# Split stores and moved transfers in a one-core attention and expert block

**Trace summary.** The page is one execution under the profiler, slowest core; times in us unless marked ns, Lnnn a source line. Parts: engine busy times, 40 slices in busy tenths (PEclk is TensorE's granted clock), DMA queues, the critical chain, the costliest instruction groups (busy, mean ns, idle before and its releaser), DMA issues.

```text
span 1535.5 us, 21281 instructions
## 1 busy us (share of the span) xinstructions
PE 1456.0 (95%) x7160; PEld 913.3 (59%) x7160; DVE 977.7 (64%) x1850; ACT 785.2 (51%) x1430; POOL 1153.0 (75%) x655
## 2 busy tenths in 40 slices
PE   6999999899999998999999899999999999999997
PEld 5755556566655665666555566666655566565376
DVE  5756666566565666666566557676646677775574
ACT  3454655555455545555545445455544556555332
POOL 0376879788897778877879678888878899899411
PEclk9999999999999999999999899999999999999999
DMA  6354635565334433346532534243454122220001
GB/s 207 104 156 141 218 107 180 149 214 157 113 119 157 135 99 91 97 145 200 152 110 62 180 104 127 61 124 119 152 159 149 32 50 63 50 63 22 22 1 55
DMA packets 81851, 178.34 MB, mean 116 GB/s; under 512 B 19392, under 2 KB 26576, under 8 KB 80080
## 3 DMA queue, kind: packets, MB, share of 16 engines
q1 hardware_dynamic: 70240, 133.46, 30.7%
q10 hardware_dynamic: 11168, 42.47, 7.6%
q0 software_dynamic: 336, 1.07, 0.3%
HBM read 119.30 MB, written 56.88 MB: 115 GB/s over the span
## 4 chain that ended last, share of the span: by engine, by line
PE 80%; DVE 7%; issue 4%; DMA 4%; POOL 2%; ACT 1%; SPq 1%; ACTq 0%; POOLq 0%; DVEq 0%
PE w L689 24%; PE pv L848 14%; PE sc L836 13%; PE mx L826 13%; PE w L733 5%; DVE mxc L1147 3%; PE mx L800 3%; POOL Psum L592 2%; PE mx L689 1%; PE mx L760 1%; DMA stack<-qk_parts 1%; PE w L741 1%; DMA wqk_s<-wqk_parts 1%; PE sc L689 1%; DMA den_parts<-spread_s 1%
## 5 line engine op out<-in xcount | busy, mean ns | idle before, releaser
L1147 DVE TENSOR_REDUCE mxc<-mx 128x1 f32<-128x512 f32 x1024 | 683.3, 686 | 429.0 <-PE mx L826 426.2
L992 ACT ACTIVATE P<-sc 128x512 f32<-128x512 f32 x1024 | 603.3, 598 | 513.9 <-PE sc L836 488.2
L592 POOL TENSOR_TENSOR Psum<-Psum,P 128x1024 f32<-128x1024 f32 x290 | 683.8, 2384 | 33.6 <-ACT P L992 31.8
L836 PE MATMUL sc<-stack 98*128 98x512 f32 x1024 | 463.8, 455 | 8.2 <-ACT P L992 7.0
L826 PE MATMUL mx<-stack 96*128 96x512 f32 x1024 | 409.9, 405 | 15.6 <-DMA stack<-qk_parts 5.1
L836 PEld LDWEIGHTS sc<-stack 98*128 98x128 f32 x1024 | 194.7, 190 | 101.3 <-issue 38.4
L826 PEld LDWEIGHTS mx<-stack 96*128 96x128 f32 x1024 | 196.6, 192 | 96.0 <-issue 28.1
L848 PE MATMUL pv<-P,V 128*32 128x512 f32 x2048 | 252.0, 610 | 0.0
L589 POOL TENSOR_TENSOR Psum<-P 128x1024 f32<-128x1024 f32 x50 | 118.6, 2388 | 125.4 <-ACT P L992 91.5
L689 PE MATMUL w<-xT_s,wqk_s 128*128 128x512 f32 x504 | 163.7, 415 | 21.5 <-DVE xT_s L1163 13.8
L848 PEld LDWEIGHTS pv<-P,V 128*32 128x32 f32 x2048 | 56.9, 111 | 131.5 <-issue 109.3
(11 more groups left out here) (172 smaller groups left out, 1220.9 us busy)
## 6 DMA issues: line engine op xcount, KB each, us to landing
stack<-qk_parts SPq DMA_DIRECT2D x186, 256.0 KB, 4.5
qk_parts<-split SPq DMA_DIRECT2D x56, 512.0 KB, 3.4
wqk_s<-wqk_parts SPq DMA_DIRECT2D x40, 512.0 KB, 4.4
den_s<-den_parts SPq DMA_DIRECT2D x124, 64.0 KB, 2.0
r_f<-x ACTq DMA_DIRECT2D x3, 2048.0 KB, 9.8
wide<-a_parts ACTq DMA_DIRECT2D x3, 2048.0 KB, 9.4
out<-r_f SPq DMA_DIRECT2D x12, 512.0 KB, 3.4
xT_s_f<-xT ACTq DMA_DIRECT2D x5, 1024.0 KB, 7.4
```

Of the source, the lines that this page charges most:

```text
L592: pool.tensor_tensor(sums(s)[:, i, :], sums(s)[:, i, :], P[:, unit % NP, :], ALU.add).then_inc(add_done, 1)
L836: pe.matmul(sc[c][:, :], stack(s, i)[0:KS, 0, 128 * kb:128 * kb + 128], stack(s, i)[0:KS, 1, 512 * c:512 * c + 512], start=True, stop=True ...
L992: act.activation(P[:, unit % NP, 512 * c:512 * c + 512], sc[c][:, :], ACT.Exp).then_inc(exp_done, 1)
L1147: dve.tensor_reduce(mxc[:, q % 2, at:at + 1], BANK["max", g][:, :], AX.X, ALU.max).then_inc(mx_done, 1)
```

**Old kernel.**

| what | value |
|---|---|
| median of three runs | 1537.07 us (1535.35 to 1539.03) |
| the profiled execution's own time | 1537.44 us |
| its span | 1535.5 us |
| TensorE matmul busy | 1456.0 us (95%) |
| GpSimd busy | 1153.0 us (75%) |
| VectorE busy | 977.7 us (64%) |
| ScalarE busy | 785.2 us (51%) |
| moved by the transfers | 178.34 MB, mean 116 GB/s |
| x's parts stored, 2048 KB twice | issued at 468.3 and 843.0 us, 6.3 us to landing at the shortest, 10.5 at the longest |
| A's parts stored, 2048 KB | issued at 258.6 us, 7.3 us |
| x's parts read again, 2048 KB twice | issued at 740.4 and 1114.9 us, 10.4 us |
| weight slices read, 512 KB, 40 times | median 4.4 us |

**Computes.**

```
x  : 4 x 1024 x 512 float32, 16 heads of 32
xq, xk, xv = x @ wq.T, x @ wk.T, x @ wv.T
probs = softmax(einsum('bqhd,bkhd->bhqk', xq, xk))        # no scale
x = layernorm(x + (einsum('bhqk,bkhd->bqhd', probs, xv)) @ wo.T)
logits = x @ Wr.T + br                                     # 8 experts of rank 64
h = einsum('nd,erd->ner', x, A); y = einsum('ner,eor->neo', h, B) / 64
out = layernorm(x + y[argmax(logits)] * max(softmax(logits)))
```

**Patch.** Both `tail` slots and places of issue change. The parts of A, B and x are stored in four transfers each, at halves of their own, and what waits for them counts four times as many. Stores of a quarter of x come eight halves after its high part. The low parts of x's second turn are made three halves apart where they were two apart. x's parts are read again 7 halves ahead of the batch, not 4; the residuals are asked for at half 12, not 6. The chunks of a batch's last slot end at half 24, and those of the next slot begin at half 6. The last slot of every batch counts as a `tail`, with two adds fewer on GpSimd and eight matmuls more for its denominators. `den_at` gives half 6 to slots 13, 21 and 29 (before: 3, 3 and 11) and half 3 to slots 16 and 24 (before: 6). At the start, x's second half is issued once the first has landed.

```diff
@@ -122,7 +122,7 @@
             for n, pieces in enumerate(spread(outputs[6 + first:] + expert_pieces(batch - 1, fill), [1] * 5)):
                 PLAN[at + 2 + n] = pieces
             if not final:
-                TO[at + 7], FROM[at + PAIRS] = 27, 8
+                TO[at + 7], FROM[at + PAIRS] = 24, 6
             PLAN[at + 7] = tiles("part", 0, 0, 6) if final else qks(batch + 1, 14, 2) + tiles("v", batch + 1, 0, 4)
 
     OPENING = qks(0, 0, 4) + tiles("v", 0, 0, 6) + [("max_t", 0)] + tiles("v", 0, 6, 2)
@@ -170,17 +170,17 @@
                 load, first, step = HALVES * (PAIRS * (batch - 1) + 1) + 3, HALVES * (PAIRS * (batch - 1) + 1) + 11, 4
             else:
                 load = 1 + max(half for half, done in ENDS.items() if ("qk", 16 * batch + 7) in done)
-                first, step = load + 6, 2
+                first, step = load + 6, 3
             LOAD_X[load] = batch, c
             for kt in range(KT):
                 place = first + step * kt
                 X_HIGH[place - (batch == 1)] = X_LOW[place + 1] = batch, turn, kt
                 if batch == 1:
                     X_PASS[place] = batch, turn, kt
-            if batch > 1 and turn == 0:
-                KEEP_X[place + 14] = batch
+                elif turn == 0:
+                    KEEP_X[place + 8] = batch, kt
         if batch > 1:
-            AGAIN_X[HALVES * PAIRS * batch - 4] = batch
+            AGAIN_X[HALVES * PAIRS * batch - 7] = batch
 
 
     SPLIT_AT, WR_AT = {"a": HALVES * 4, "b": HALVES * 5 + 28}, HALVES * 2 + 20
@@ -206,7 +206,7 @@
         return s % 2 == 1 and (s < PAIRS - 1 or s > PAIRS * (B - 1))
 
     def tail(s):
-        return s < PAIRS or s == LAST
+        return s < PAIRS or s % PAIRS == PAIRS - 1
 
     def adds(s):
         return UNITS - 2 - 2 * tail(s)
@@ -217,7 +217,7 @@
     def den_at(s):
 
 
-        return 6 if tail(s - 1) or s % PAIRS == 0 else 11 if second(s) != second(s - 1) or s % PAIRS == 2 else 3
+        return 6 if s <= PAIRS or s % PAIRS == 5 else 11 if second(s) != second(s - 1) or s % PAIRS == 2 else 3
 
 
     def blocks(s, k):
@@ -515,6 +515,8 @@
                 sp.dma_start(tokens(out, b, t, n), res(b)[:, t:t + n, :]).then_inc(out_stored, 16)
 
             for c in range(2):
+                if c:
+                    sp.wait_ge(x_loaded[0], 16)
                 sp.dma_start(x_half(0, c)[0][:, 1, :, :], xT_v[:, :, 512 * c:512 * c + 512]).then_inc(x_loaded[c], 16)
             load_raw(1, slice(128, 256))
             store_qk(0)
@@ -605,12 +607,14 @@
                 pool.wait_ge(dev_step, 3 * group + 3)
                 pool.tensor_tensor(nmr[:, g], nmean[:, 0:n], rstd[:, g], ALU.mult).then_inc(nmr_done, 1)
 
-            def normalise(s, added, deviations):
+            def normalise(s, added, deviations, lows):
 
                 b, p = divmod(s, PAIRS)
                 pool.wait_ge(add_done, added)
                 if deviations:
                     pool.wait_ge(nmr_done, deviations)
+                if lows:
+                    pool.wait_ge(x_lo, lows)
                 pool.wait_ge(rden_loaded, 64 * (s + 1))
                 pool.wait_ge(pv_copied, s + 1)
                 if p == 0 and b:
@@ -634,7 +638,7 @@
                 pool.wait_ge(ab_hi, KT * n + kt + 1)
                 pool.tensor_tensor(r_s[:, KT + kt, :], r[:, KT + kt, :], r_s[:, kt, :].bitcast(f32), ALU.subtract).then_inc(ab_lo, 1)
 
-            added = deviations = 0
+            added = deviations = lows = 0
             for half in range(HALVES * SLOTS):
                 s, h = divmod(half, HALVES)
                 for kind in ("o", "z"):
@@ -644,12 +648,14 @@
                             deviations += 1
                 for back in (1, 2):
                     if s >= back and norm_half(s - back) == half:
-                        normalise(s - back, added, deviations)
+                        normalise(s - back, added, deviations, lows)
                 if h % 2 and 2 <= h // 2 < adds(s) + 2 and (s < LAST or h % 4 == 1):
                     add(s, h // 2)
                     added += 1
                 if half in X_LOW and X_LOW[half][0] > 1:
                     x_low(*X_LOW[half])
+                    batch, turn, kt = X_LOW[half]
+                    lows = 2 * KT * batch + KT * turn + kt + 1
                 if half == WR_AT + 1:
                     pool.wait_ge(wr_hi, 1)
                     pool.tensor_tensor(wr_s[:, :, 1, :], wr_f[:, :, 1, :], wr_s[:, :, 0, :].bitcast(f32), ALU.subtract).then_inc(wr_lo, 1)
@@ -907,16 +913,16 @@
 
             def load_x(b, c):
                 if b > 1 and c == 0:
-                    act.wait_ge(x_kept, 16 * (b - 1))
+                    act.wait_ge(x_kept, 16 * KT * (b - 1))
                     act.wait_ge(qk_ready, 16 * b + 8)
                 elif b:
                     act.wait_ge(qk_ready, 16 * b)
                     act.wait_ge(v_ready, KB * b)
                 act.dma_start(x_half(b, c)[0][:, 1, :, :], xT_w[:, :, S * b + 512 * c:S * b + 512 * c + 512]).then_inc(x_loaded[c], 16)
 
-            def keep_x(b):
-                act.wait_ge(x_lo, 2 * KT * b + KT)
-                act.dma_start(x_d[b - 2], xT_s[:, :, :, :].bitcast(f32)).then_inc(x_kept, 16)
+            def keep_x(b, kt):
+                act.wait_ge(x_lo, 2 * KT * b + kt + 1)
+                act.dma_start(x_d[b - 2, :, :, kt, :], xT_s[:, :, kt, :].bitcast(f32)).then_inc(x_kept, 16)
 
             def again_x(b):
 
@@ -929,12 +935,12 @@
                 act.wait_ge(slices_stored, 32 * SLICES)
                 act.wait_ge(qk_ready, 16)
                 if n:
-                    act.wait_ge(ab_stored, 16)
+                    act.wait_ge(ab_stored, 16 * KT)
                 act.dma_start(r[:, KT:2 * KT, :], (aT, bT)[n].rearrange("(k p) n -> p k n", p=128)).then_inc(ab_raw, 16)
 
-            def store_ab(n):
-                act.wait_ge(ab_lo, KT * (n + 1))
-                act.dma_start((a_d, b_d)[n].rearrange("p a k d -> p (a k) d"), r_s[:, :, :].bitcast(f32)).then_inc(ab_stored, 16)
+            def store_ab(n, kt):
+                act.wait_ge(ab_lo, KT * n + kt + 1)
+                act.dma_start((a_d, b_d)[n][:, :, kt, :], r_s[:, kt:2 * KT:KT, :].bitcast(f32)).then_inc(ab_stored, 16)
 
             def load_res(b):
                 if b + 1 == B:
@@ -944,13 +950,13 @@
                     act.wait_ge(out_stored, 64 * b)
                 else:
                     act.wait_ge(qk_ready, 16)
-                    act.wait_ge(ab_stored, 32)
+                    act.wait_ge(ab_stored, 32 * KT)
                 act.dma_start(res(b), tokens(x, b, 0, KB)).then_inc(r_loaded, 16)
 
             def load_ab(b):
 
                 act.wait_ge(v_ready, KB * (b + 1))
-                act.wait_ge(ab_stored, 32)
+                act.wait_ge(ab_stored, 32 * KT)
                 if b == 1:
                     act.wait_ge(wv_stored, 16)
                 act.dma_start(wide[:, :, :, :].bitcast(f32), a_d).then_inc(a_loaded, 16)
@@ -1075,7 +1081,7 @@
                 b, p, h = s // PAIRS, s % PAIRS, half % HALVES
                 if half in LOAD_X:
                     load_x(*LOAD_X[half])
-                if h == 6 and p == 0 and b:
+                if h == 12 and p == 0 and b:
                     load_res(b - 1)
                 if h == 2 and p == 1 and b + 1 == B:
                     load_res(b)
@@ -1084,14 +1090,14 @@
                 if h == 2 and p == 7 and 0 < b < B - 1:
                     load_wv(b + 1)
                 if half in KEEP_X:
-                    keep_x(KEEP_X[half])
+                    keep_x(*KEEP_X[half])
                 if half in AGAIN_X:
                     again_x(AGAIN_X[half])
                 for n, place in enumerate(SPLIT_AT.values()):
                     if half == place - 8:
                         load_raw_ab(n)
-                    if half == place + 38:
-                        store_ab(n)
+                    if half in range(place + 20, place + 20 + 4 * KT, 4):
+                        store_ab(n, (half - place) // 4 - 5)
                 if half % HALVES == MAX_AT and s < LAST:
                     copy_max(s + 1)
                 for n in ends(half - 4, "lg"):
```

**Estimate beforehand.** TensorE was taken to bound the kernel, busy in 1,456 of 1,535.5 us, with only waits and slow clock to win back. Terms 5 + 4 + 1 + 3 + 4 + 1 = 18 us, counted as 10, gave 1,527 us (1,516 to 1,537).

**After the run.** Change in run time: -0.39%.

The changed kernel takes 1529.51 us (median of 20 runs, 1524.81 to 1537.47), against 1536.57 us of the kernel before (median of 20 runs): a ratio of 0.9961, with a 95% interval of 0.9944 to 0.9979. That is 0.39% or some 6 to 7 us faster. 1,527 had been forecast.

A forecast was written before the change was run, and what follows sets the result against it.

The forecast's parts named there:

- 5 us of wait and 4 of clock: At 846 us, the weight load behind x's 2 MB store: storing in quarters, earlier, wins 5 us of wait, 4 of clock.
- 1 us from two other weight waits: TensorE's two other waits for weights, beside the one at 846 us: 1 us won.
- Three halves more ahead may save 3 of 5.1 us: Ahead of a batch, x's reload collides with the stack load at 742.88 us; issuing it earlier may save 3 us.
- Denominators of the 13th and 21st slot three halves later: 4 us: In the 13th and 21st slot, later denominators take most of TensorE's 6.9 us of waits for GpSimd: 4 us won.
- The ordered opening gives 1.: At the kernel's start, the ordered opening wins 1 us.
- I take nothing there: At 285 us, the 5.5 us wait behind the exponentials lies well after A's store landed (258.6): no gain counted.
- Part of it will reappear as waits behind the next engine, so I count somewhat over half.: Through the stages GpSimd is at 0.75 to 0.9, so of the 18 us summed only 10 are counted.
- The way to the other side,: ScalarE waits for low parts before issuing quarters; exponentials stall some 3 us in eight places; time 1,546; chance of slower 0.09.

**Why the prediction's time held though several of its steps missed.**

The main cause of the outcome is a gain of 17.5 us from three parts of the change (the stores in quarters of A with B and of x, and the denominators of slots 12 and 20 three halves later), of which one other part, asking for the residuals at half 12 instead of 6, takes 9.4 us back. With the three parts alone the kernel took 1520.59 us (0.9886 of the time before); with the changed kernel's residuals put back to half 6 it took 1520.1 (0.990). (The lengths of slots below are between ScalarE's copies of the outputs of successive pairs of heads, of one trace each.)

The forecast was 1,527 us from a sum of 18 us cut to 10. The measured change is 0.39% or 6 to 7 us, within the range. The sum is near 17.5, but by terms that missed on both sides, and the cut was made for another reason than the one that holds. That the time came out 2.5 us from the forecast is in part luck: a gain of 7 us at slot 5 without a term and a loss of 9 without a term nearly cancel.

- **"5 us of wait and 4 of clock" for x's store in quarters, and 1 us from two other weight waits.** The mechanism was right and the size twice too large. The whole stores took 6.3 and 6.4 us to land (the 10.5 given for them ahead of the prediction is of a reading of x), and the next load of weights met the second. Slot 18, where that store had met the load, went from 58.12 to 53.62 us, and back to 58.59 with x stored whole. The wait fell from 5.2 to 2.5 us, not to nothing, and the clock still fell after it. The windows of the kernel before (us; busy us of TensorE, weight loads, VectorE, ScalarE, GpSimd; clock; transfer share; GB/s):

```profile
840.00:852.00 12.00, 7.82 (x40) 5.61 (x32) 5.06 (x8) 6.47 (x12) 3.98 (x7) 0.93 0.69 260
852.00:880.00 28.00, 25.73 (x127) 16.73 (x127) 15.90 (x32) 12.21 (x24) 22.11 (x10) 0.91 0.51 153
880.00:905.00 25.00, 24.26 (x113) 15.49 (x114) 13.93 (x29) 10.31 (x20) 16.77 (x9) 0.86 0.27 75
```

And of the changed one:

```profile
840.00:852.00 12.00, 9.50 (x43) 5.85 (x45) 6.61 (x12) 6.71 (x12) 1.79 (x2) 0.88 0.34 119
852.00:880.00 28.00, 25.97 (x138) 16.00 (x130) 16.97 (x40) 11.93 (x23) 27.71 (x13) 0.93 0.47 139
880.00:905.00 25.00, 25.00 (x131) 16.95 (x127) 15.00 (x25) 12.85 (x24) 17.20 (x8) 1.00 0.37 106
```

  The time lost to the clock, (1 - clock) x length, is 6.9 us before and 3.4 after, but that counts slow clock while TensorE waits as well. Over the slot itself TensorE's idle time fell by 2.7 us and its busy time by 1.8 (50.92 to 49.08, for the same 246 matmuls): so the clock gave back 1.8 us and not 4, and the wait 2.7 and not 5. The other two weight waits, 2.5 us before, are 2.6 with the three parts alone; in the changed kernel one of 1.4 is left. The term is half of the 10 us given. The quarters are not only smaller but also issued 18 to 6 halves earlier than the whole store, and no run tells which of the two did it.
- **"Three halves more ahead may save 3 of 5.1 us" for reading x again.** Wrong. The 5.1 us of waits for stack loads did go, but 6.5 us of waits for the maxima's load came in their place: the read is issued at 732.7 us and takes 8.5, and the four small transfers of the maxima are issued from 734.51. The slots at the batch's edges are longer, not shorter: 15 with 16 took 89.02 and 89.30 us in the two kernels with the old edge and 90.91 to 93.24 in the five with the new one, 23 with 24 took 88.28 and 89.53 against 89.30 to 91.30. Reading x at 4 halves ahead again, with the rest of the new edge left, made the waits longer (10.8 us), so it is not the distance alone; the part of the edge that is at fault is open.
- **Denominators of the 13th and 21st slot three halves later: 4 us.** Right, and too small: 5.7 us in slots 12 and 13, and 1.0 in 20 and 21, which one trace alone cannot tell. With the old halves put back, 5.2 and 1.2 us returned and the kernel took 1537.1 us. The forecast took 4 us of waits of 4.2 and 1.3 us there and no slow clock: over slots 12 and 13 TensorE's idle time fell by 4.2 us and its busy time, which grows with a slow clock, by 1.5.
- **"The ordered opening gives 1."** The weights of the first slice now land after 7.01 us, not 10.38, and TensorE, whose longest wait this is, starts at 10.45 instead of 13.81 us. Where the clock falls in the opening varies from execution to execution, so one trace is not enough: at the end of slot 1 the six traces with the new opening stand at 138.91 to 142.01 us (mean 140.8), the two with the old one at 142.84 and 144.77. That is 3 us, on few traces.
- **"I take nothing there" for the 5.5 us wait behind the exponentials at 285 us.** This step failed, and it was the largest single gain: slot 5 went from 44.38 to 37.76 us, and back to 43.60 with A and B stored whole. The argument was that A's store, issued at 258.6 and 7.3 us long, had landed before. It had. That the whole store is the cause is shown by putting it back; the way to the wait is read from the traces: four small issues on SyncE's queue took 4.28 us beside the store instead of 2.47, the weight load behind them went out later, the store of the denominators beside that took 6.6 us to land instead of 4.8, and behind it the store of the queries' parts fell behind the load of B (at 277.95 against 276.3; now at 275.33 against 275.6) and took 7.13 us, not 4.24. ScalarE waits for that landing before its next exponentials.
- **The residuals at half 12 had no term.** The prediction does not speak of them. No one waits for them, but they were now issued at 381.0 us, 11.6 us later than with half 6, and the 8 KB store of the denominators, on which the chain of waits already ran in the kernel before, shares the transfer engines with them: from its issue to the next load 11.2 us instead of 4.4. GpSimd then waits 8.4 us, TensorE 7.3, the clock goes to 0.60 for 11 us, and slot 8 takes 55.52 us, not 47.11. The Trainium skill, in "DMA: Bandwidth & Descriptors", section "Issuing engines are not separate DMA queues", says that transfers issued by different engines run on the same 16 engines and interleave. By that rule the small store on SyncE's queue pays for the large load on ScalarE's, and the trace agrees: 11.2 us beside the load, 4.4 without it.
- **"Part of it will reappear as waits behind the next engine, so I count somewhat over half."** The waits spared did not reappear: each of the three gains was lost in about its full size when its part was undone (5.8, 5.0 and 6.4 us in its slots), and all three came together when they were made alone. What took back some 11 us was not a general loss but mostly the residuals (9.4 us), and the batch's edges (2.7 us between the two traces).
- **The way to the other side,** ScalarE standing still for each low part before it issues a quarter, did not happen: slot 9, with x's first four quarters, is 43.99 us before and 43.98 after, slot 17, with x's others, 44.13 both times, and slot 4, with A's, 36.69 and 36.68.

**What to carry to other kernels.**

A large transfer for which nobody waits still has a price if it meets a small one that lies on the chain of waits. Look in that chain for the small transfers issued within its landing time, on any queue, and give it a place where there are none; here a load issued 11.6 us later cost 9.4 us. A store that has landed may still be the cause of a wait some 15 us later, by what it pushed behind another transfer, so follow the issuing queue's timeline and the landings between. Do not add a wait and (1 - clock) x length, which counts the slow clock within the wait a second time: TensorE's busy and idle time, for the same matmuls, split a gain without that. When a change is a bundle, compare lengths slot by slot before its parts are undone: most repeat within 0.2 us and show at once that a small net gain is a large gain with a loss in it.

**What the runs showed of the hardware.**

An 8 KB store took 11.2 us from its issue to the load that waits for it while 2 MB were loaded through another queue, and 4.4 us without. The wait that it caused cost more than its length: TensorE idled 7.3 us and had a mean clock of 0.60 over 11 us. Of the 18.9 us of span that the three good parts saved, by one trace each, 13.2 were idle time of TensorE and 5.7 less busy time for the same matmuls, that is slow clock behind waits of which the removed parts were 2.7 to 5.5 us each. The changed kernel gained its 7.4 us of span with the mean clock unchanged at 0.981; with the residuals back at half 6 it is 0.988. Four small issues took 4.28 us while a 2 MB store was under way through another queue, and 2.47 without it; beside a 2 MB load they took 2.47 too.
